# Moving the step-size magnitudes, two normalisations and the gate dots within a Mamba step, with a 128-row bias product

**Trace summary.** How to read it: one execution, slowest core, us unless ns; L and a number is a source line. 1 busy time by engine, 2 the same in 40 slices (tenths; PEclk the granted TensorE clock), 3 DMA queues, 4 the chain that set the end, 5 groups by cost and what they waited for, 6 DMA issues and landing times. The chain is left out here.

```text
span 740.5 us, 16147 instructions
## 1 busy us (share of the span) xinstructions
PE 634.7 (86%) x4499; PEld 468.0 (63%) x4526; DVE 594.7 (80%) x1543; ACT 455.3 (61%) x868; POOL 247.9 (33%) x295
## 2 busy tenths in 40 slices
PE   6899999999999999999989984879999999996000
PEld 5667557475564847557564863668888888885000
DVE  4989769898998989899798875567878787784593
ACT  4245573847558394664848342757777777784197
POOL 2121021205336071542607422025343434344042
PEclk9999999999999999999999998899999999999555
DMA  5643252154634437364835742466656655410974
GB/s 143 201 141 55 86 85 65 44 125 177 137 121 109 114 116 143 118 141 146 209 104 166 244 151 71 107 157 144 152 142 155 158 141 151 97 51 10 291 249 142
DMA packets 124502, 99.19 MB, mean 134 GB/s; under 512 B 60433, under 2 KB 114588, under 8 KB 124317
## 3 DMA queue, kind: packets, MB, share of 16 engines
q1 hardware_dynamic: 108028, 68.82, 32.5%
q0 software_dynamic: 16416, 29.67, 17.1%
HBM read 62.42 MB, written 33.68 MB: 130 GB/s over the span
## 5 line engine op out<-in xcount | busy, mean ns | idle before, releaser
L1859 POOL DMA_INDIRECT scratch_ys<-ye,place x78 | 85.3, 1094 | 148.9 <-ACT ye L1905 109.9
L58 PE MATMUL up<-xe_s,words 128*128 128x256 bf16 x936 | 110.4, 276 | 15.5 <-DVE xe_s L2009 15.5
L58 PE MATMUL down<-words,h_s_e 128*128 x936 | 110.2, 274 | 1.9 <-DVE yb L1993 1.1
L58 PE MATMUL bank<-words 128*128 128x512 bf16 (+1 forms) x567 | 107.6, 343 | 4.9 <-DVE logits L1034 3.3
L58 PEld LDWEIGHTS up<-xe_s,words 128*128 x936 | 92.2, 99 | 28.3 <-issue 16.6
L58 PEld LDWEIGHTS down<-words,h_s_e 128*128 128x128 bf16 x936 | 90.4, 98 | 16.2 <-issue 3.5
L58 PE MATMUL bank<-xn_s,mlp_w 128*128 128x512 bf16 x368 | 85.2, 384 | 3.7 <-DVE xn_s L757 2.9
L58 PEld LDWEIGHTS bank<-words 128*128 128x128 bf16 x576 | 55.2, 98 | 51.2 <-issue 6.5
L483 POOL DMA_INDIRECT scratch_zs<-rows,pos x64 | 73.4, 1146 | 41.9 <-DVE pos L1084 23.2
L58 PE MATMUL bank<-mlp_w,shared 128*128 128x256 bf16 x768 | 86.5, 273 | 0.0
L58 PEld LDWEIGHTS bank<-mlp_w,shared 128*128 128x128 bf16 x768 | 75.0, 98 | 10.6 <-issue 0.4
(11 more groups left out here) (243 smaller groups left out, 1147.9 us busy)
## 6 DMA issues: line engine op xcount, KB each, us to landing
xb<-scratch_zs SPq DMA_DIRECT2D x156, 64.0 KB
words<-scratch_ys SPq DMA_DIRECT2D x16, 514.0 KB, 8.7
scratch_abel<-staged SPq DMA_DIRECT2D x8, 514.0 KB, 4.9
abel_all<-scratch_abel SPq DMA_DIRECT2D x8, 514.0 KB
x_in<-in_x SPq DMA_DIRECT2D x8, 512.0 KB, 4.9
words<-in_out_b_row SPq DMA_DIRECT2D x8, 512.0 KB, 3.6
x_res<-in_mlp_b_row SPq DMA_DIRECT2D x8, 512.0 KB, 3.7
words<-in_x POOLq DMA_DIRECT2D x8, 512.0 KB, 7.8
```

Source lines behind the costliest of these rows:

```text
L58: last = nc.tensor.matmul(dst, lhs(a, k), rhs(b, k), start=start and n == 0, stop=stop and n == total - 1)
L1859: nc.gpsimd.indirect_dma_start(out=ys_dram[:, :], out_offset=bass.IndirectOffsetOnAxis(ap=place[:, k, s:s + 1], axis=0), in_=ye[:, k % 2, ...
```

**Old kernel.**

- time, median of 3 runs: 740.85 us (740.34 to 744.39)
- profiled execution: 742.61 us, its span 740.5 us
- PE busy over the span: 634.7 us (86%)
- DVE busy: 594.7 us (80%)
- ACT busy: 455.3 us (61%)
- POOL busy: 247.9 us (33%)
- length of a steady step (gates at 256.02 us to gates at 299.42 us): 43.4 us
- 254 to 296 us: PE, DVE, ACT busy of 42 us: 40.73, 38.47, 26.89 us
- granted TensorE clock in that stretch: 1.00

**Reference program.**

```python
xn = _layernorm(x, norm1_w, norm1_b)
gate, gate_gate = jnp.split(xn @ gate_w + gate_b, 2, axis=-1)
gate, gate_gate = jax.nn.silu(gate), jax.nn.silu(gate_gate)
u = xn * gate @ state_w + state_b
Bm = gate_gate @ state_w + state_b
delta = jax.nn.softplus(jnp.mean(xn @ state_w + state_b, axis=-1, keepdims=True))
y = _selective_scan(jnp.exp(-delta), delta * Bm * u)      # h = dA * h + dBu
x = x + y @ out_w + out_b
mlp = gelu(_layernorm(x, norm2_w, norm2_b) @ mlp_w1 + mlp_b1) @ mlp_w2 + mlp_b2
x = _layernorm(x0 + (x + mlp))                            # end of the first layer
...
xn = _layernorm(x) * ln_gamma + ln_beta
abel_out = gelu(xn @ abel_w + abel_b)
logits = xn @ moe_gate_w + moe_gate_b
topw, topi = jax.lax.top_k(logits, 2)
moe_out = sum over the two experts of softmax(topw) * (gelu(xn @ ew1 + eb1) @ ew2 + eb2)
moe_out = moe_out @ expm(gens[0]) @ expm(gens[1]) @ expm(gens[2])
gate = sigmoid(concatenate([abel_out, moe_out]) @ gc_w + gc_b)
return _layernorm(x + (x + abel_out * (1 - gate) + moe_out * gate))
```

**Modification.** In steps of i >= 2 ScalarE takes the two magnitudes (absolute value and relu of the step size) after the seventh gelu and ahead of the branch gelus, and no longer ahead of the first gelu. The head of norm 1's rows is a copy on ScalarE, no longer one on VectorE. On VectorE norm 3's tails stand ahead of norm 1's statistics; norm 1's rows stand behind the logits, the routing and the eighth gelu tail; the dots of the gate column stand behind the scans and their tails. The bias product of the branch contracts over 128 rows (of which two were filled before, the others are zeros) and no longer over two.

```diff
-        tok_bl, bias2 = sb("tok_bl", [1, TW], BF16), sb("bias2", [2, TW + NE], BF16)
+        tok_bl, bias2 = sb("tok_bl", [1, TW], BF16), sb("bias2", [P, TW + NE], BF16)
...
@@ ScalarE, norm1
+                act.wait_ge(xn_r, 2 * i + 2)
+                wait(act, gate_done, 4 * i)
+                wait(act, zz_done, i)
+                nc.scalar.activation(xn_s[:, 0], xn[:, :, :], ACT.Copy).then_inc(xn_head, 1)
...
@@ ScalarE, the step
-                magnitudes(i)
+                if i < LAG:
+                    magnitudes(i)
                 if i > 0:
                     gelus(i - 1, range(0, 2))
...
                     else:
                         gelus(i - 1, range(2, HC - 1))
                     if i >= LAG:
+                        magnitudes(i)
                         branch_gelus(i - LAG)
...
@@ VectorE, norm1_split
-                split(xn_s, xn[:, :, :], xn_head, xn_tail, i)
+                dve.wait_ge(xn_head, i + 1)
+                nc.vector.tensor_tensor(xn_s[:, 1], xn[:, :, :], xn_s[:, 0], ALU.subtract).then_inc(xn_tail, 1)
...
@@ VectorE, end of scans
                     nc.vector.tensor_tensor(y_s[:, 1, c], y[:, c], y_s[:, 0, c], ALU.subtract).then_inc(y_tail, 1)
+                if j >= 0:
+                    dots(j)
...
@@ VectorE, routed
-                for k in range(3):
+                for k in range(4):
                     gelu_tail(gj, k)
-                if gj + 2 < BATCHES:
-                    norm1_stats(gj + 2, gj % 2)
-                gelu_tail(gj, 3)
                 if j >= 0:
                     z4_tails(j)
                 else:
                     pair_sum()
-                for k in range(4, HC - 2):
+                if gj + 2 < BATCHES:
+                    norm1_stats(gj + 2, gj % 2)
+                for k in range(4, HC - 1):
                     gelu_tail(gj, k)
-                if gj + 2 < BATCHES:
-                    norm1_rows(gj + 2, gj % 2)
-                gelu_tail(gj, HC - 2)
...
                 gelu_tail(gj, HC - 1)
-                if j >= 0:
-                    dots(j)
+                if gj + 2 < BATCHES:
+                    norm1_rows(gj + 2, gj % 2)
...
@@ TensorE, branch
-                    nc.tensor.matmul(out[:, 0:TW + NE], ones[0:2, :], bias2[:, :], start=True, stop=False)
+                    nc.tensor.matmul(out[:, 0:TW + NE], ones[:, :], bias2[:, :], start=True, stop=False)
```

**Estimate beforehand.** The prediction took TensorE to set the pace of steady steps, with its waits around the branch products. Six steps give 7.2 us, last branches perhaps 1, start copies perhaps cost 1: 740.85 - 7 = 734.0 us, range 731.0 to 739.0.

**Effect.** New time over old: 0.9875, so faster.

The changed kernel took 731.81 us (median of 5 runs, 731.5 to 733.48) against 740.85 us: a ratio of 0.9875, 95% interval 0.9851 to 0.9898. It is 9.0 us faster; the forecast was 734.0 us in a range of 731 to 739.

What follows compares the result with a forecast made beforehand.

Steps and rivals of the forecast that it cites:

- The pace of the step, and six steps of it: Steady steps: TensorE sets the 43.4 us pace; state products start 1.2 us sooner a step, 7.2 us over six steps.
- The last two branches, 1 us: The last two branches, beyond the six steady steps, may save another 1 us.
- TensorE's branch, 1.4 us: TensorE reaches the state products about 1.4 us sooner: 0.8 us from four bias products, 0.57 us from norm 3's tails.
- The branch gelus, 4 times 0.38 us: On ScalarE, after the magnitudes (1.24 us), four gelus of 0.38 us end near 277.8 instead of 278.45 us.
- The early gelus: On ScalarE, without the two magnitudes ahead of it, a step's first gelu can start about 0.95 us sooner.
- The bias product: On TensorE, a 128-row bias product streams like its neighbours, saving 0.2 us at each of four, 0.8 us a step.
- The costs: Dots take 1.5 us from VectorE before norm 2, head gives 0.7 back, just hidden; ScalarE head copies may cost 1 us.
- The rival: Magnitudes delay branch gelus and dots delay norm 2, each step 0.7 us longer, 745 us; chance of slower 0.08.

**Why the prediction was right.**

The main cause is VectorE's order in the middle of a step. Before, norm 1's rows (1.5 us) and a gelu tail (0.7 us) stood on VectorE ahead of the logits, and the state products on TensorE wait for those logits. With VectorE's order put back and all else of the change kept, the kernel took 741.03 us (ratio to before 1.0001, 0.9973 to 1.0028). With VectorE's order alone, made on the kernel before, it took 737.54 us (ratio 0.9960, 0.9938 to 0.9982). The whole change took 731.81 us. The profile of the kernel before has a case of its own: its step 7 has no rows of norm 1 to make, as no sequence is left, and there the state products start without a wait, 20.07 us behind the turn of norm 2's rows on TensorE that opens a step (at 345.52 us), and not 21.4 to 21.8 us behind it as in the five steps ahead:

```profile
365.59 5.34 PE L58 MATMUL bank<-words 128*128 128x512 bf16 x24
```

The rows can cost more than their own time, because they need an inverse root that GpSimd computes behind eight indirect DMA issues. In the kernel before VectorE waited for it 1.2 us in five steps. With the order put back in the changed kernel it waited 5.6 us, up to 2.29 us at a time, and TensorE up to 2.83 us for the logits. After the two longest of these waits TensorE ran at a granted clock of 0.50, and its state products took 7.03 us instead of 5.34. So not all of the 9.2 us between 741.03 and 731.81 us is the order's own price: the trace gives 3.9 us of 12.3 to the order, 5.0 to the waits for the root and 3.4 to the clock.

- *The pace of the step, and six steps of it.* The forecast said that TensorE sets the step of 43.4 us, that its losses stand around the branch products, and that 1.2 us a step go. Right in place and kind: the step fell from 43.52 to 41.80 us, and the state products start 1.59 us sooner behind the turn (19.88 and not 21.47 us, where the forecast had 20.26); what follows them took 21.93 us in both. The term was sized 0.4 to 0.5 us a step too small. The count of six was wrong: five steps gave 8.58 us, but in step 7, which had no rows of norm 1 in the way, the state products start only 0.20 us sooner.
- *The last two branches, 1 us.* This gain isn't there. From the turn of step 7 to the first expert product the profile has 118.83 us before and 119.62 after. The products of a last branch did get shorter, 3.93 to 3.19 us, but TensorE spent more of this stretch at its lower clock level (mean granted clock 0.94 against 0.96): 16 products behind a wait of 2.22 us took 5.40 us at 0.50, and before, behind a wait of 1.81 us, 3.72 us at 1.00. Whether the clock falls there differs between profiles: with the statistics put back it stayed up behind the same 2.22 us. So that the sum came within 2.2 us of the measured time is in part luck: steps sized too small, and a sixth step and last branches that gave almost nothing.
- *TensorE's branch, 1.4 us.* It was sized as 0.8 us for the four two-row bias products and 0.57 us for the wait for norm 3's tails. Both sizes hold. From the first bias product to the eighth chunk of the MLP the trace has 4.89 us before (273.20 to 278.09, the first of six products of that chunk missing in the records, so about 4.7) and 3.19 us after. The bias products gave their 0.2 us each: the load of a two-row product is preceded by 0.22 us of idle time, that of a 128-row product by none, though the loads themselves take 91 and 98 ns. The Trainium skill says that a weight load of 32 rows takes as long as one of 128 ("TensorE: Matmul & The Clock Gate", LDWEIGHTS (loading the stationary operand)), and the trace agrees to within 7 ns with two rows. It also says that a change of tiling mode drains the engine ("TensorEngine Tiling (Array Packing)", Key Properties); the idle time before the two-row loads fits that, but no run here shows what mode they were in.
- *The branch gelus, 4 times 0.38 us.* This is the term that was mis-sized most within a step. The gelu's row showed 0.38 us, but back to back the four take 1.20 us and not 1.52, 0.27 us apart, since they overlap. Priced so, ScalarE ends at 19.1 instead of 19.4 us behind the turn, and the trace has 19.12. Two smaller errors nearly cancel in this: the gelus came 0.79 us sooner and not 0.95, and the magnitudes took 1.14 us to the start of the gelus and not 1.24. VectorE then released the state products 0.76 us behind the last gelu, where the forecast had 0.85 instead of 1.41; that part, norm 1's rows off this path, was right.
- *The early gelus.* The forecast gave the magnitudes' move about 0.95 us at the first gelu; it was 0.79 us. With the magnitudes put back ahead of the gelus the kernel took 735.39 us, so the move is worth 3.6 us (2.9 by the ratios, 2.0 in the five steps). Not because ScalarE ends the branch sooner: with the magnitudes first it ends 0.36 us sooner still. It is VectorE that profits, since its queue of norm 3's tails, statistics and gelu tails starts 0.79 us earlier and reaches the logits in time. The forecast had the gain and not this path.
- *The bias product.* The forecast let its 0.8 us a step go partly into the wait for the gelus and logits. With two rows put back the kernel took 737.13 us, 5.3 us more; with 128 rows alone on the kernel before, 739.87 us, no difference that can be told (ratio 0.9988, 0.9966 to 1.0010). The same edit is worth nothing or 5 us, by whether VectorE's order still holds back the state products. Of the 0.58 us that two rows cost a step, only 0.18 us are at the state products; 0.4 us come by the eighth gelu, ln, delta and the scans, a path that the forecast didn't have.
- *The costs.* The dots behind the scans were to be just hidden by 0.7 us of room before norm 2's turns. They were: in the timeline after, the turn starts with no wait, 0.28 us behind the rows' end (252.37 and 252.65 us). An extra 1 us at the start for the head copies on ScalarE isn't seen: the norm 2 turn of step 2 came at 127.92 us before, and between 127.24 and 128.51 us in the seven changed kernels that were profiled, of which the five with the copies on ScalarE span that range and the two without lie at 128.38 and 128.43. The head copy was never undone alone, so its own worth isn't known.
- *The rival.* It had the magnitudes hold back the branch gelus and the dots hold back norm 2, for 745 us. It didn't come about. The magnitudes do hold back the branch gelus, by 0.36 us against the kernel with the magnitudes first, but these still end 0.94 us sooner behind the turn than before (19.12 and not 20.06 us), and norm 2's turn starts without a wait.

What stays open: within VectorE's order, the place of norm 3's tails is worth little (with the statistics put back ahead of them the kernel took 733.53 us, ratio 0.9904, 0.9871 to 0.9937, and the states start at the same 19.88 us). The rest of the order, norm 1's rows behind the logits and the dots behind the scans, was only undone together. The trace speaks for the rows: the dots stand behind the logits on VectorE in either order, and from the state products to the next turn the kernel before, the one after and the one with the order put back (where its clock stayed up) all take 21.93 us. The dots had to leave their place so that the rows, 1.4 us, could take it. That is read from the traces, and no run has the rows or the dots moved alone.

**What to carry to other kernels.**

When several engines come to one point within a microsecond of each other, edits to them don't add up: here the bias product was worth nothing before VectorE's order was right and 5 us behind it. Find which engine releases the point last, and move out from in front of the released work whatever itself waits for a slow or irregular engine. Then price each other edit by all the paths that leave its engine, also the one that goes on behind the point, and price a run of small instructions by the distance of their starts, not by the duration of one. When steps that do the same work differ in length, look at the granted clock of each before putting the difference down to a wait; and look for a step that happens to lack the suspected work, which is an experiment that the trace holds already.

**What the runs showed of the hardware.**

- Four 128x256 gelus in a row took 1.20 us, 0.27 us apart, though a single one is recorded with 0.38 us.
- A 2x272 bf16 product among 128-row ones starts 0.21 us behind the one before and 0.21 us ahead of the next, with 0.22 us of idle time before its weight load; as a 128x272 product it streams 0.11 us apart from both, at nearly the same recorded duration (0.285 and 0.279 us).
- GpSimd's indirect DMA issue of one [128 x row] tile, from 130 to 350 us in the eight profiles, took 0.96 us in nearly half of the cases, 0.99 to 1.52 us in the others and once 2.10 us, and the small operations queued behind it on GpSimd are late by as much. In that one case VectorE waited 2.29 us.
- With VectorE's order put back, TensorE was granted a clock of 0.50 after it had waited 2.13 and 2.83 us in a stream that was else dense, and 24 products took 7.03 us instead of 5.34; after waits of 0.94, 1.87 and 1.88 us it stayed at 1.00. Near the end of the phase a wait of 2.22 us was followed by 0.50 in the kernel after (16 products in 5.40 us) and by 1.00 with the statistics put back (3.72 us), so a wait of one length can do either.
